# Reordered transfers in four places, and a sum of seven planes by halving adds

### What does this kernel compute?

```python
x = L0_attn_x                                 # (2, 8192, 1024) f32
xn = _layernorm(x)
x = x + attn(xn) + ffn(xn)

def attn(x):                                  # D=1024, 16 heads of 64
    h = _rmsnorm(x, norm1_scale)
    q, k, v = split(h @ w_qkv)
    # each token looks back at fixed offsets: 0..32, 48, 64, 96, 128, 192, 256, 384, 512, 768, 1024, 1536
    scores = einsum(q, k[t - offsets]) * scale + pos_bias     # -inf where t < offset
    out = einsum(softmax(scores), v[t - offsets])
    x = x + out * sigmoid(h @ w_gate + b_gate) @ w_out
    h2 = _rmsnorm(x, norm2_scale)
    return x + silu(h2 @ w_ffn_gate) * (h2 @ w_ffn_up) @ w_ffn_down

def ffn(x):                                   # ternary weights with a scale per output; hidden width 4096
    h = silu(tlin(x, w1)) * tlin(x, w2)
    h = gelu(tlin(h, h1))                     # 4096 x 4096
    h = gelu(tlin(h, h2))                     # 4096 x 4096
    return tlin(h, w3)
```

### Which lines change?

It does five things. (1) Start: the second to fourth weight matrices wait until the second half of block 0's x has landed, and block 1's x waits until the second weight matrix has landed. (2) The identity matrix, loaded after the first stage before, is loaded ahead of block 1's x. (3) At each layer change, reloads 0 to 3 are issued together, ahead of the attention's transfers of the next two points; reload 4 comes one point earlier. (4) In the last matrix, the four reloads of `s_R1` and the first two of `s_gT` are issued by ScalarE, one for each step, and no longer by SyncE between the loads of x. (5) The seven weighted sparse values are added by three contiguous adds (7 to 4, 4 to 2, 2 to 1 planes of 256 columns), each waiting for the one before, in place of one strided reduction.

```diff
         def total(u):
             n0 = NV * u
             v.wait_ge(v_att, n0 + 11)
-            v.tensor_reduce(s_acc[:, :], s_prod[:, :].rearrange("p (o e) -> p e o", o=NSP),
-                            axis=AX.X, op=ALU.add).then_inc(v_att, 1)
+            n, k = NSP, N_HALVE * u
+            while n > 2:
+                m = n // 2
+                v.tensor_add(s_prod[:, 0:m * 256], s_prod[:, 0:m * 256], s_prod[:, (n - m) * 256:n * 256]).then_inc(v_half, 1)
+                n, k = n - m, k + 1
+                v.wait_ge(v_half, k)
+            if n == 2:
+                v.tensor_add(s_acc[:, :], s_prod[:, 0:256], s_prod[:, 256:512]).then_inc(v_att, 1)
...
+        a.wait_ge(t_h, 7 * NP)
+        a.wait_ge(v_att, NV * NU)
+        a.wait_ge(t_av, NU)
+        a.wait_ge(q_spA, spA[NP - 1])
         for G, (kind, f, oc, sl) in enumerate(sched):
+            if kind == "w3" and f == 0:
+                if oc:
+                    a.wait_ge(t_p, G)
+                if oc < 4:
+                    a.dma_start(s_R1[:, oc * 8192:(oc + 1) * 8192],
+                                d_hid[1].ap()[:, oc * 8192:(oc + 1) * 8192]).then_inc(q_R1[oc], 16)
+                elif oc < 6:
+                    b = oc - 4
+                    a.wait_ge(q_gd, 16 * NU)
+                    a.dma_start(gT3[b], d_gT.ap().rearrange("c p t -> p c t")[:, :, b * 512:(b + 1) * 512]).then_inc(q_gT[b], 16)
...
         for i in range(4):
+            if i == 1:
+                g.wait_ge(q_x0[1], 16)
             load_wm(i)
...
+        s.dma_start(s_id[:, :], ident_in.ap()).then_inc(q_id, 16)
+        s.wait_ge(q_wm[1], 16)
         s.dma_start(x323[1], x_in.ap()[1]).then_inc(q_x0[2], 16)
...
-        s.dma_start(s_id[:, :], ident_in.ap()).then_inc(q_id, 16)
         table(0)
...
                 attend(p0 + 1)
                 if i == 15:
                     reload(r, 0)
+                    reload(r, 1)
+                    reload(r, 2)
+                    reload(r, 3)
...
                 attend(p0 + 2)
-                if i == 15:
-                    reload(r, 1)
-                    reload(r, 2)
-                elif n == NP - 1:
+                if n == NP - 1:
                     reload_h0(1)
                     reload_h0(2)
                 attend(p0 + 3)
                 if i == 15:
-                    reload(r, 3)
+                    reload(r, 4)
...
                 attend(p0 + 4)
-                if i == 15:
-                    reload(r, 4)
...
-                if k == 1:
-                    s.wait_ge(q_spA, spA[NP - 1])
-                if 1 <= k < 5:
-                    load_R1(k - 1)
-                if k == 5:
-                    s.wait_ge(q_gd, 16 * NU)
-                    load_gT(0)
-                if k == 6:
-                    load_gT(1)
```

More of the change, by code:

```diff
@@ L299, in build_nc @@
     v_att, v_fix, v_fin = sem("v_att"), sem("v_fix"), sem("v_fin")
-    v_r = sem("v_r")
+    v_r, v_half = sem("v_r"), sem("v_half")
     v_r1, v_xn2, v_pre = sem("v_r1"), sem("v_xn2"), sem("v_pre")
@@ L409, in build_nc @@
     NV = 16
+    N_HALVE, n = 0, NSP
+    while n > 2:
+        N_HALVE, n = N_HALVE + 1, n - n // 2
     sp_runs = _runs(sparse)
@@ L929, in total @@
             v.wait_ge(v_att, n0 + 11)
-            v.tensor_reduce(s_acc[:, :], s_prod[:, :].rearrange("p (o e) -> p e o", o=NSP),
-                            axis=AX.X, op=ALU.add).then_inc(v_att, 1)
+            n, k = NSP, N_HALVE * u
+            while n > 2:
+                m = n // 2
[4 more added lines that the diff above has]
+                v.tensor_add(s_acc[:, :], s_prod[:, 0:256], s_prod[:, 256:512]).then_inc(v_att, 1)
+            else:
+                v.tensor_copy(s_acc[:, :], s_prod[:, 0:256]).then_inc(v_att, 1)
             v.wait_ge(a_ex, 4 * (u + 1))
@@ L1652, in store_o1 @@
             s.dma_start(d_o1.ap()[oc][:, hf * 1024:(hf + 1) * 1024], s_oo[k & 1][:, :]).then_inc(q_o1[k & 1], 16)
-        def load_R1(k):
-            s.dma_start(s_R1[:, k * 8192:(k + 1) * 8192], d_hid[1].ap()[:, k * 8192:(k + 1) * 8192]).then_inc(q_R1[k], 16)
         def load_xnb(b):
@@ L1662, in load_gT @@
         def load_gT(b):
-            if b >= 2:
-                s.wait_ge(t_o, 8 * (b - 1))
+            s.wait_ge(t_o, 8 * (b - 1))
             s.dma_start(gT3[b & 1], d_gT.ap().rearrange("c p t -> p c t")[:, :, b * 512:(b + 1) * 512]).then_inc(q_gT[b & 1], 16)
```

### What did one profiled run look like?

One profiled execution on the slowest core, in us unless ns is written; L12 is line 12 of the kernel. 1 busy time (PEld: TensorE's weight loads), 2 busy tenths in 40 slices (PEclk: granted clock), 3 DMA queues, 4 the chain that ended last, 5 costly groups with the idle time before them and its releaser, 6 DMA issues.

```text
span 3337.7 us, 45565 instructions; the slowest of 8 cores (3317.3 to 3337.7 us)
## 1 busy us (share of the span) xinstructions
PE 3172.4 (95%) x15771; PEld 1466.3 (44%) x16088; DVE 1866.2 (56%) x2380; ACT 934.5 (28%) x1656; POOL 205.9 (6%) x384
## 2 busy tenths in 40 slices
PE   5999899999998999999999999799998699999999
PEld 2444344444443444444444444344443344444444
DVE  3432288877776677768887777676763023211122
ACT  3544343323222332333333333233331001111100
POOL 0000000000000000000000000000000000000000
PEclk9999999999998999999999999899999899999999
DMA  8852356576678666676566676767667987444365
GB/s 191 209 161 104 106 116 132 111 153 138 144 156 222 132 140 143 133 158 128 116 124 146 144 155 143 212 135 150 130 138 185 231 230 189 114 76 76 73 168 169
DMA packets 236142, 490.83 MB, mean 147 GB/s; under 512 B 36096, under 2 KB 154256, under 8 KB 226576
## 3 DMA queue, kind: packets, MB, share of 16 engines
q0 software_dynamic: 54720, 234.38, 40.4%
q1 hardware_dynamic: 181200, 253.52, 24.6%
HBM read 618.61 MB, written 96.23 MB: 214 GB/s over the span
## 4 chain that ended last, share of the span: by engine, by line
PE 80%; DMA 11%; DVE 4%; issue 3%; ACT 1%; SPq 1%; DVEq 0%; ACTq 0%; POOLq 0%
PE p_f L671 40%; PE p_f L780 17%; PE p_f L647 10%; PE p_gm L539 9%; DMA s_xx<-x_in 3%; DMA s_F<-d_frm 2%; PE p_o L725 2%; DMA s_slab<-h_in 1%; DMA s_R<-d_hid 1%; DMA d_g<-s_gs 1%; DMA s_x<-x_in 1%; PE p_PT L599 1%; DVE s_acc L930 1%; PE p_S L591 1%; ACT s_P L1235 0%
## 5 line engine op out<-in xcount | busy, mean ns | idle before, releaser
L671 PE MATMUL p_f<-s_F,s_slab 128*128 128x512 bf16 x4669 | 1054.8, 380 | 30.8 <-DMA s_F<-d_frm 22.2
L671 PEld LDWEIGHTS p_f<-s_F,s_slab 128*128 128x128 bf16 x4784 | 461.0, 98 | 560.5 <-issue 32.8
L671 PE MATMUL p_f<-s_F,s_blk 128*128 128x512 bf16 x2330 | 531.4, 382 | 15.5 <-DMA s_F<-d_frm 7.1
L671 PEld LDWEIGHTS p_f<-s_F,s_blk 128*128 128x128 bf16 x2384 | 229.8, 98 | 284.2 <-issue 23.9
L539 PE MATMUL p_gm<-s_wm,s_xa 128*128 128x512 bf16 x1381 | 310.3, 383 | 14.7 <-DVE s_xa L835 7.4
L780 PE MATMUL p_f<-s_xn,s_slab 128*128 128x512 bf16 x1380 | 305.0, 381 | 5.9 <-ACT s_hatt L1370 4.4
L780 PE MATMUL p_f<-s_R,s_slab 128*128 128x512 bf16 x1002 | 229.2, 387 | 37.6 <-DVE s_oo L1130 25.0
L647 PE MATMUL p_f<-s_blk,s_slab 128*128 128x512 bf16 x913 | 219.9, 382 | 20.4 <-DVE s_stA L1002 7.7
L539 PEld LDWEIGHTS p_gm<-s_wm,s_xa 128*128 128x128 bf16 x1408 | 138.6, 99 | 185.4 <-issue 23.4
L780 PEld LDWEIGHTS p_f<-s_xn,s_slab 128*128 128x128 bf16 x1408 | 138.2, 98 | 172.5 <-issue 7.9
L1291 ACT ACTIVATE s_stA<-s_tm,s_cst 128x512 bf16<-128x512 f32 x188 | 134.5, 720 | 275.4 <-DVE s_tm L1081 178.8
(11 more groups left out here) (142 smaller groups left out, 3118.7 us busy)
## 6 DMA issues: line engine op xcount, KB each, us to landing
s_slab<-h_in POOLq DMA_DIRECT2D x171, 512.0 KB, 6.9
s_ksp<-d_kv SPq DMA_DIRECT2D x192, 256.0 KB, 5.6
s_blk<-h_in POOLq DMA_DIRECT2D x85, 512.0 KB, 6.4
s_slab<-w_in POOLq DMA_DIRECT2D x54, 512.0 KB, 5.5
s_slab<-wf_in POOLq DMA_DIRECT2D x22, 1024.0 KB, 9.1
s_F<-d_frm SPq DMA_DIRECT2D x10, 1920.0 KB, 24.8
d_hid<-s_stA SPq DMA_DIRECT2D x32, 512.0 KB, 3.2
s_R<-d_hid SPq DMA_DIRECT2D x8, 2048.0 KB, 29.6
```

The source lines that it names most:

```text
L671: mm = t.matmul(bank, wt[:, j * 128:(j + 1) * 128], s_F[i // 16][form][:, j * 512:(j + 1) * 512], start=(start and j == 0), stop=(j == 15) ...
```

### How long did it take before?

| | |
|---|---|
| Time, median of 3 | 3341.44 us (lowest 3340.95) |
| The profiled execution | 3339.26 us, span 3337.7 us |
| TensorE matmuls busy | 3172.4 us (95%) |
| VectorE busy | 1866.2 us (56%) |
| ScalarE busy | 934.5 us (28%) |
| Moved | 490.83 MB, mean 147 GB/s |
| Software queue (weights), hardware queue | 40.4% and 24.6% of the 16 DMA engines' span |
| VectorE f32 add, 512 columns (L1064) | 691 ns |

### What was predicted before the run?

TensorE, busy 95% of the span, sets the end; only its 165 us idle and the slower clock can be won. Gains of 3 + 16 + 18 + 4 + 0 = 41 us off 3341.4 give 3300 us, range 3272 to 3325.

### Did it help?

Change in run time: +0.41%.

The kernel became slower: 3358.31 us (median of 20 runs, lowest 3350.5) against 3343.46 us for the kernel before in the same series; the ratio is 1.0041 with a 95% interval of 1.0022 to 1.0061. In 7 of these 20 runs, and in some of every kernel's, the cores of one die or of both ran at a lower clock: these slow runs count in the medians in us, but not in the ratios or the profiles. The profiled execution took 3352.59 us with a span of 3351.1 us, 13.4 us more than before. VectorE's busy time fell from 1866.2 to 1792.0 us; TensorE's is 3187.1 us (part of the difference to 3172.4 us is matmuls that the trace before lacks: 15,771 of them against 16,088).

The account below looks back on a forecast made before the run.

Parts of the forecast that it names:

- the last matrix: Last matrix: TensorE waits 25.0 us for evictions, which wait for x behind 2 MB reloads; 18 us gained.
- the second queue frees x: Last matrix: reloads on another queue no longer hold up the loads of x; 18 us gained.
- The limit set by the DMA engines: Last matrix: DMA is 0.91 busy, capping the gain at 18 us where the window loses about 28 us.
- Layer changes: Two attention stretches where TensorE waits 29.3 us for spilled forms; reloads issued earlier gain 8 us each, 16 in all.
- halving adds: VectorE's sum of weighted values: about 1.9 us in place of 3.24, freeing some 85 us of VectorE; 3 us gained.
- this saturation: Layer changes: transfers stay near saturation, with DMA at 0.98 in the second; 8 us counted for each.
- Identity: Identity matrix loaded early: TensorE's 7.1 us wait for it goes, but the first query tile then waits; 4 us gained.
- Start: First stage: block 0 maybe 5 us earlier, but block 1 later, stopping TensorE about as long; zero net.
- The strongest way to end slower: Block 1 over 20 us late stalls the start 15 us; layer changes and the last matrix gain nothing; 3352 us.

### Why was the prediction wrong?

I forecast 3300 us, 41 us less; the kernel takes 3358.3 us against 3343.5 us, a ratio of 1.0041 (1.0022 to 1.0061).

**Main cause: the last matrix, forecast as 18 us won, cost 17 us.** The step that failed was "the second queue frees x". I saw that loads of x stood behind the 2 MB reloads in SyncE's queue, and took ScalarE's queue for a way past them. But the same 16 DMA engines serve both queues, and while both had work they moved packet for packet: 333 packets of the one and 333 of the other in 28 us. ScalarE was to issue one reload for each step of the last matrix. It got there late, when two of those steps were over, and issued all four, 8 MB in rows of 16 KB, within 14 us. In the 42 us from its first issue on its queue moved 495 packets with 7.32 MB, and SyncE's 415 packets with only 0.36 MB. The second load of x, which had stood ahead of the reloads in the one queue and landed in 12.8 us, now took 55.4 us, and the third, which had stood behind the first reload, 55.8 us in place of 47.8 us. TensorE stood for 44.1 us in one piece, where it had waited 25.0 us in all. The stretch from the first w3 matmul to the first output projection grew from 166.6 to 183.8 us (medians over the cores). With this part alone put back, it was 166.5 us and the kernel's ratio to the one before 0.9995 (0.9984 to 1.0006); with this part alone made in the kernel before, it was 183.8 us and the ratio 1.0037 (1.0003 to 1.007).

**The limit set by the DMA engines was named, and the gain under it not reached by any order tried.** I called the DMA engines, 0.91 busy there, a limit on the gain. On the slowest cores their share times the length of the stretch is 153 us in the kernel before, 151 us in the changed one, and 156 to 160 us in the three with the reloads spread, held back until x had landed, or cut into small rows. TensorE's nine products need only 9 x 13.8 = 124 us. By that count some 15 us were there to win, close to my 18. But spread over the steps the reloads gave a stretch of 168.3 us (ratio 1.0006), and held back until x had landed 171.2 us (0.999): in the second the loads of x took 11.1 and 12.8 us, and TensorE waited 31.7 us for the reloads in place of 11.3 us. That the bytes are what keeps the stretch long is argued from these sums and not shown: the product is no fixed amount (141 to 159 us over all cores and kernels), in the first 40 us or so the share was only about 0.75 in every order, and with the reloads spread one core took 154.6 us. What is shown is that an order can lose: after the burst the share was 0.75 for 85 us, while TensorE caught up on steps that it could have done during the burst.

**Layer changes and halving adds: forecast 16 + 3 us, measured 3 to 5 us together.** The step that failed was to count an earlier landing of the spilled forms as time won. The reloads did come earlier: the waits for the forms fell from 29.3 to 11.4 us. But what they passed came later, and TensorE's waits of all kinds around the two layer changes (1000 to 1120 us and 2060 to 2160 us, medians over the cores) were 15.7 and 18.1 us before and 14.5 and 18.4 us after. A key and value tile that stood behind the reloads took 45.5 us to land, and TensorE waited 8.6 us for it; the waits for VectorE's sums of weights rose from 2.0 to 6.5 us, and one of 5.2 us for a form made by VectorE is new. The DMA share in the second change was 1.01 (before 0.98): I had named this saturation and still counted 8 us for each. The half with the first change became 2.6 us shorter and that with the second 2.4 us, but the kernel with only the last matrix changed, which has neither part, was also 2.5 us shorter in the second half and level in the first. These parts were not run one by one, so how the few microseconds divide is open.

**The halving itself was nearly sized, and off the path as forecast.** It takes 2.07 us in place of 3.24 us. I had said 1.9, though three adds of 1,536 columns in all come to 2.07 us by the 691 ns for 512 that I started from. VectorE's busy time fell by 74 us, and no more than those few microseconds of the time can come from it.

**Identity: forecast 4 us, measured none to 2 us.** Loaded early, the identity matrix no longer holds up the W steps, where TensorE had waited 7.1 us for it. But the first query and key tiles are loaded no earlier (the first query tile at 391.3 us, before 385.0 us), so TensorE waits for them, 2.7 and 3.0 us, some 13 us into the W steps. Those steps grew from 240.0 to 244.9 us. With the start put back and the identity left early, the time to the first H step is 622.5 us; with the old start and the old identity it was 622.4 us, and 624.2 us in the kernel with only the last matrix changed.

**Start: forecast zero net, measured 2 to 3 us lost.** The first projection matmul came at 32.5 us in place of 40.0 us. But block 1's x, held back until the second weight matrix was in, was issued at 30.4 us and landed at 48.9 us, its squares held up ScalarE's evictions, and TensorE's waits for them rose from 5.2 to 14.1 us. Taking out the waits that hold back the weights and block 1 brought the first W matmul from 380.5 to 377.2 us and the first H step from 625.4 to 622.5 us.

The strongest way to end slower that I had named, a late block 1 with nothing won elsewhere, was not the one that came, and that its 3352 us lies near the measured time is chance; the last matrix could get worse, and I had not considered it. With 3 to 5 us won, 17 and 2 to 3 us lost and the identity near zero, the stretches add up to the 15 us that were measured.

### What carries over to other kernels?

A second queue isn't a second path. When the DMA engines are full, the two hardware queues here took turns, and the one with 16 KB rows had 52.5% of the engines' time where the one with short rows had 3.7%. In one queue, a small transfer that is issued first is at least ahead of the bulk. Before moving a bulk transfer to another queue, look at which small, late transfer is under way beside it, and check that waits meant to space the bulk are still closed when the engine that issues it gets there. Where the DMA share times the length of a stretch is close to the length, count the bytes first; of the orders tried here, none made the slowest core's stretch shorter than it was. And a wait that shrinks is time won only if the waits around it do not grow: take the sum of all waits in the window.

### What did the runs show of the hardware that was not expected?

- Two hardware queues that both had work were served packet for packet whatever the packets' size: 333 to 333 in 28 us with rows of 16 KB against short rows (4.93 against 0.34 MB), and 425 to 424 in 23 us with the same reloads cut into rows of 2 KB. A store of 64 KB in 256-byte rows took 30.3 us beside the first and 13.7 us beside the second, and 9.6 us with no reload beside it.
- Issuing 32 transfers of 256 KB from ScalarE took 99.55 us in a stretch with full DMA engines: a single issue took 1.58 us in the median and up to 12.94 us. The four of 2 MB took 0.33 to 0.40 us each.
- While TensorE stood for 44 us, its granted clock was 0.54 in that window, near the lower of its two levels (1.2 of 2.4 GHz). It was 0.61 in the first 5 us after it resumed (2639 to 2644 us) and 1.00 in the next 5 us.
